# Routing tables of a two-expert layer: token weights stored in two parts, transfers gated by the rows they need, table marks in bfloat16

## The chip, the cores and the metric

The kernel runs on one core of one Trainium2 chip. The metric is the device time of one execution in microseconds (us). The core has a matrix engine (TensorE, "PE" in the profile, its weight loads "PEld"), a vector engine (VectorE, "DVE"), a scalar engine (ScalarE, "ACT"), GpSimd ("POOL") and a sync engine ("SP"). SP, ACT and POOL can each start transfers (DMAs) between the chip's memory (DRAM) and the on-chip memory; sixteen DMA engines carry them out. Engines work through their own instruction streams in order and meet only at semaphores: an instruction may wait until a semaphore has reached a number, and may raise one when it is done. A DMA raises its semaphore by 16 when it has landed.

## The reference

There are 2048 tokens of 256 numbers. A cross-attention over 1601 context rows plus the tokens themselves gives each token an update, then a mixture of experts gives it another:

```
x = x + xattn(ctx_768, layernorm(x), mask, ...)
z = layernorm(x)
probs = softmax(z @ router_w.T)                  # 8 experts
weights, indices = top_k(probs, 2)
weights = weights / (weights.sum(-1) + 1e-6)
h = silu(gate) * up,  gate, up = split(z @ w13[e])   # 512 + 512 columns
y = h @ w2[e]
x = x + sum over the 2 chosen e of weights[e] * y[e]
```

The kernel computes each expert only for the tokens that chose it. The 4096 (token, choice) rows are sorted by expert and cut into blocks of 128 rows, with room for 39 blocks (`NBLK`).

## The kernel before, in words

A prologue normalises context and tokens and forms keys, values and queries. Sixteen attention units follow (4 blocks of 512 queries times 4 heads); POOL and ACT also split the experts' weights into two parts there (`wsp_d`). After the last unit come the last four token tiles (`NF` to `NT`), then the routing tables, and then the expert blocks. The change touches the routing tables and the start and end of the expert blocks.

**Routing tables.** There are 16 token tiles of 128 tokens. The first 11 (`NA`, "part A") are routed while the last attention unit runs, the last 5 (`NR`, "part B") behind it. For each token `wd` holds its weight for each of the 8 experts. VectorE's `shares` forms it from the softmax terms `ex`; ACT then stores it beside the normalised row in `xln_d` (columns 256 to 263, line 798), in one store for all 16 tiles. `rr` is the row within a block and `blk` the block of each (token, choice). `mov` marks in which block each choice lies (32 choices x 39 blocks; `mov1`, written at line 1180, lies with `mov` in the profile's names), `ohr` marks its row (128 marks per choice), and 32 matmuls of `ohr` with `mov` (line 1491, 22 for part A and 10 for part B) give the table of token numbers. From it come `gidx` (which row of `xln_d` to fetch for each place of each block) and `sidx` (which row of `out` to add to).

**Expert blocks.** POOL fetches ("gathers") the 128 rows of a block by `gidx` into `xg` (line 555), PE transposes them (`bXe`, line 1539) and multiplies with the expert's weights (`bG`, `bU`, `bY`), and POOL adds the result into `out` by `sidx` ("scatter", line 572). A scatter waits until the one before it has landed. POOL's order is gather of block s, then scatter of block s-3. Where the block number is a constant, the gather takes its indices from a column of `gidx`; the scatter always copies its column into `ring_s` first (line 566). Steps before 5 and the last three are written out, the others are a hardware loop of two steps.

**Weight loads.** SP loads each expert's weights in two halves of 1536 KB (`load_w`, line 378). Experts 0, 1 and 5 are loaded at the end of attention, expert 2 when the last projection is done, then 4, 3, and, when the first two gathers have landed and the tables are done (`routed`), 6 and 7. `rows_out` tells POOL that all rows of `out` and `xln_d` are stored; POOL's first gather also waits for `wd_out` (the store of `wd`) and `gidx`.

The lines that order this on POOL and SP before the change:

```
pool.wait_ge(sem("gidx"), 1)
pool.wait_ge(sem("rows_out"), 1)
pool.wait_ge(sem("wd_out"), 16)
```

```
load_w(4, 0)
load_w(4, 1)
sp.wait_ge(sem("r_sh"), 4)
load_w(3, 0)
load_w(3, 1)
arrived(0)
arrived(1)
```

## Time and profile before

| | us |
|---|---|
| three runs | 1068.06 (median), 1067.65, 1069.13 |
| profiled execution | 1068.87 |
| its span (first to last instruction) | 1066.1 |
| TensorE busy in the span | 957.3 (90%) |
| VectorE busy | 711.4 (67%) |
| POOL busy | 567.5 (53%) |
| ScalarE busy | 484.2 (45%) |

The busy shares are averages over stages that differ: attention lasts to about 798, the last tiles to about 813, the routing tables to about 831, the expert blocks from 844 to the end. In the rows, times count from the span's start. The number behind a start is the duration; what stands in brackets is how long the engine sat idle before and what ended that. In a chain row the number behind the start is the length of that piece of the chain.

### The profile page before, as it was taken

To read this page: it belongs to the slowest core of one execution; us is meant where nothing else is said; L and a number is where in the kernel's file an instruction comes from. 1 tells how busy PE (TensorE), PEld (TensorE's weight loads), DVE (VectorE), ACT (ScalarE), POOL (GpSimd) and SP (SyncE) were. 2 spreads that over 40 slices of the span, in tenths; PEclk is the share of its full clock that TensorE was granted. 3 is DMA by queue.
4 is the path that set the end of the run, shared out by engine and by line. 5 is a ranking of instruction groups with operands and counts; after the bars stand their busy time and mean duration, and the time that the engine had idled before them with its cause. 6 is when DMAs were issued, how large, how long until landed. Compare 5 with 4: busy or idle time off the path is not lost.

```text
span 1066.1 us, 15449 instructions
## 1 busy us (share of the span) xinstructions
PE 957.3 (90%) x4544; PEld 622.9 (58%) x4545; DVE 711.4 (67%) x1418; ACT 484.2 (45%) x752; POOL 567.5 (53%) x437
## 2 busy tenths in 40 slices
PE   2699869999999999999999999999994299999994
PEld 1565535556555556556556656556544278888883
DVE  3889886776786776786776776776787244444542
ACT  0456625545555455555555655655552022332321
POOL 5130016776677666676766676676600145556552
PEclk9899968999999999999999999999997599999998
DMA  6010021121122221221222122121439753333332
GB/s 184 20 46 15 0 94 55 53 72 60 60 69 66 70 69 61 73 70 65 69 71 65 65 80 65 60 85 55 160 134 367 275 193 55 50 55 50 51 54 25
DMA packets 70610, 87.49 MB, mean 82 GB/s; under 512 B 12603, under 2 KB 66812, under 8 KB 68508
## 3 DMA queue, kind: packets, MB, share of 16 engines
q1 hardware_dynamic: 52046, 70.73, 18.8%
q0 software_dynamic: 7488, 10.39, 6.1%
q10 hardware_dynamic: 11022, 5.71, 1.9%
q8 instruction: 27, 0.44, 0.2%
q14 instruction: 27, 0.22, 0.1%
HBM read 50.03 MB, written 36.77 MB: 81 GB/s over the span
## 4 chain that ended last, share of the span: by engine, by line
PE 70%; DVE 6%; issue 4%; DMA 3%; ACT 2%; ACTq 0%; POOL 0%; POOLq 0%; DVEq 0%
PE bPV L1400 20%; PE bM L1320 10%; PE bS L1389 9%; PE bS L1390 8%; DVE mpart L972 2%; PE bG L1501 2%; PE bH L1518 2%; PE bY L1501 2%; PE bG L1503 2%; PE bG L1502 2%; PE bY L1503 2%; PE bY L1502 2%; PE bU L1503 2%; PE bU L1501 2%; PE bU L1502 2%
## 5 line engine op out<-in xcount | busy, mean ns | idle before, releaser
L972 DVE TENSOR_REDUCE mpart<-bM 128x1 f32<-128x464 f32 x492 | 295.4, 634 | 126.3 <-PE bM L1320 124.8
L492 POOL TENSOR_TENSOR acc_p<-acc_p,PT 128x1024 f32<-128x1024 f32 x120 | 302.6, 2521 | 104.2 <-ACT PT L751 100.7
L751 ACT ACTIVATE PT<-bS 128x1024 f32<-128x1024 f32 (+1 forms) x240 | 237.5, 997 | 199.8 <-PE bS L1390 171.4
L1400 PE MATMUL bPV<-PT,V 128*64 128x512 f32 x928 | 230.6, 604 | 0.0
L1389 PE MATMUL bS<-QQ,S 128*128 128x512 f32 x464 | 189.8, 409 | 3.2 <-ACT PT L751 0.8
L1320 PE MATMUL bM<-S,QQ 128*128 128x464 f32 x492 | 174.4, 414 | 11.5 <-DVE mpart L972 6.3
L1390 PE MATMUL bS<-QQ,S 128*128 128x512 f32 x464 | 183.8, 396 | 0.0
L1320 PEld LDWEIGHTS bM<-S,QQ 128*128 128x128 f32 x492 | 84.9, 191 | 94.9 <-DVE mpart L972 70.2
L496 POOL TENSOR_TENSOR wraw<-wraw,whi 128x256 fp32r<-128x256 f32 x96 | 85.2, 888 | 69.3 <-ACT whi L712 69.3
L1389 PEld LDWEIGHTS bS<-QQ,S 128*128 128x128 f32 x464 | 87.9, 190 | 55.0 <-issue 26.0
L1400 PEld LDWEIGHTS bPV<-PT,V 128*64 128x64 f32 x928 | 58.7, 136 | 104.4 <-issue 92.9
L1390 PEld LDWEIGHTS bS<-QQ,S 128*128 128x128 f32 x464 | 87.9, 189 | 14.2
L1004 DVE TENSOR_TENSOR acc_d<-acc_d,PT 128x1024 f32<-128x1024 f32 (+1 forms) x58 | 89.4, 1542 | 0.8
L492 POOL TENSOR_TENSOR acc_p<-PT 128x1024 f32<-128x1024 f32 x15 | 38.4, 2557 | 86.0 <-ACT PT L751 86.0
L572 POOL DMA_INDIRECT out<-ysb,ring_s x39 | 62.3, 1598 | 39.0 <-POOL ring_s L566 33.0
L712 ACT CAST whi<-wraw 128x256 fp32r<-128x256 f32 x96 | 38.5, 402 | 81.3 <-DMA wraw<-w 78.1
L1221 DVE TENSOR_TENSOR hs<-hs,bU 128x512 f32<-128x512 f32 x39 | 26.8, 688 | 64.8 <-PE bU L1503 64.8
L806 ACT CAST hTe<-bH 128x512 fp32r<-128x512 f32 x39 | 22.9, 586 | 68.3 <-PE bH L1518 68.3
L555 POOL DMA_INDIRECT xg<-xln_d,gidx x5 | 5.1, 1020 | 84.5 <-issue 75.3
L555 POOL DMA_INDIRECT xg<-xln_d,ring_g x34 | 34.3, 1009 | 27.1 <-POOL ring_g L551 25.5
L1501 PE MATMUL bY<-W,hTe 128*128 x156 | 47.2, 303 | 1.5 <-DVE hTe L1215 1.5
L818 ACT CAST xTe<-bXe 128x256 fp32r<-128x256 f32 x39 | 14.6, 373 | 68.1 <-PE bXe L1539 68.1
(232 smaller groups left out, 1480.9 us busy)
## 6 DMA issues: line engine op xcount, KB each, us to landing
W<-wsp_d SPq DMA_DIRECT2D x16, 1536.0 KB, 10.5
wraw<-w SPq DMA_DIRECT2D x96, 128.0 KB, 2.4
wsp_d<-whi SPq DMA_DIRECT2D x96, 128.0 KB, 2.4
wsp_d<-wraw SPq DMA_DIRECT2D x96, 128.0 KB, 1.7
V<-x SPq DMA_DIRECT2D x1, 2048.0 KB, 13.1
xb_d<-xbs SPq DMA_DIRECT2D x16, 128.0 KB, 1.7
x<-xb_d ACTq DMA_DIRECT2D x12, 128.0 KB, 2.0
out<-x ACTq DMA_DIRECT2D x12, 128.0 KB, 1.8
```

What stands on the lines that cost most here:

```text
L492: pool.tensor_tensor(acc_p[:], one, PT[:, q % NPT, :, :], ALU.add).then_inc(sem("z_p"), 1)
L496: pool.tensor_tensor(wraw[:, n % 2, :].bitcast(F32R), wraw[:, n % 2, :], whi[:, n % 2, :].bitcast(F32), ALU.subtract).then_inc(sem("wsplit ...
L751: act.activation(PT[:, p % NPT, 0:n, :], bS[(w.h + p) % 2][:, 0:n, :], ACT.Exp).then_inc(sem("exp"), 1)
L972: dve.tensor_reduce(mpart[:, i, g:g + 1], banks[k % len(banks)][:, 0:PIECE], AX, ALU.max)\
L1004: dve.tensor_tensor(acc_d[:, 0:m, :], one, PT[:, q % NPT, 0:m, :], ALU.add).then_inc(sem("z_d"), 1)
L1320: pe.matmul(banks[k % len(banks)][:, 0:PIECE], Q2[:, h % 2, i * P:(i + 1) * P], S2[:, h, g * PIECE:(g + 1) * PIECE], start=True, stop=True ...
L1389: pe.matmul(bS[sl][:, b, :], S1[:, h, c * P:(c + 1) * P], Q1[:, h % 2, :], start=True, stop=False)
L1390: last = pe.matmul(bS[sl][:, b, :], S2[:, h, c * P:(c + 1) * P], Q2[:, h % 2, :], start=False, stop=True)
L1400: last = pe.matmul(bPV[b * D:(b + 1) * D, 0, :], V[:, c, h * D:(h + 1) * D], PT[:, p % NPT, b, :], start=c < 2, stop=c >= NK - 2, skip_gro ...
L1501: pe.matmul(out_ap, st_hi, w[:, s, 0, lo:lo + n], start=first, stop=False)
L1502: pe.matmul(out_ap, st_lo, w[:, s, 0, lo:lo + n], start=False, stop=False)
L1503: return pe.matmul(out_ap, st_hi, w[:, s, 1, lo:lo + n], start=False, stop=last_)
```

## The change

1. `wd` is stored in two parts. ACT stores part A (11 tiles) at the end of the last attention unit and part B (5 tiles) when it is formed.
2. For part B the shares are no longer formed on VectorE alone. VectorE sums `den` (after `bst`) and takes the reciprocal (after `blk`); POOL does the six other steps (`shares_b`).
3. The first gather waits for `gidx`, for both stores of `wd` and for the rows of `xln_d`. The first scatter waits for the rows of `out` and the padding rows. The `rows_out` semaphore is gone.
4. SP marks experts 0 and 1 as arrived before it loads experts 4 and 3, and loads these only when the first two gathers have landed. Experts 6 and 7 still wait for `routed`.
5. The marks `iotb`, `til`, `rr` and `blk` are bfloat16. POOL makes one more constant (`iotb`), and VectorE waits for 7 of `consts` where it waited for 6.
6. Written-out scatters take their indices straight from `sidx`, without the copy into `ring_s`.

```diff
-        til = sb("til", [P, 2 * NT], at=t2)
+        iotb = sb("iotb", [P, P], BF16, at=t2)
+        til = sb("til", [P, 2 * NT], BF16, at=t2)
-        rr = sb("rr", [P, 2, NT], at=t2)
+        rr = sb("rr", [P, 2, NT], BF16, at=t2)
-        blk = sb("blk", [P, 2 * NT], at=t2)
+        ball = sb("ball", [P, 2 * NT], at=t2)
+        blk = sb("blk", [P, 2 * NT], BF16, at=t2)
...
-            sp.wait_ge(sem("ox"), 16 * NF)
-            sp.wait_ge(sem("ol"), 16 * NF)
-            sp.wait_ge(sem("ox_t"), 16 * QB)
-            sp.wait_ge(sem("ol_t"), 16 * QB)
-            sp.wait_ge(sem("pad_out"), 16)
-            sp.sem_inc(sem("rows_out"), 1)
+            arrived(0)
+            arrived(1)
+            for k in range(2):
+                sp.wait_ge(sem(f"g_in{k}"), 16)
+            sp.wait_ge(sem("ox_t"), 16 * QB)
             load_w(4, 0)
             load_w(4, 1)
             sp.wait_ge(sem("r_sh"), 4)
             load_w(3, 0)
             load_w(3, 1)
-            arrived(0)
-            arrived(1)
-            for k in range(2):
-                sp.wait_ge(sem(f"g_in{k}"), 16)
             sp.wait_ge(sem("routed"), 1)
+            sp.wait_ge(sem("pad_out"), 16)
...
+            def shares_b():
+                sl, n = slice(NA, NT), NR
+                pool.wait_ge(sem("den"), 1)
+                pool.tensor_scalar(den[:, sl], den[:, sl], 1e-6, 1.0, ALU.mult, ALU.add).then_inc(sem("den"), 1)
+                pool.wait_ge(sem("den"), 2)
+                pool.tensor_tensor(den[:, sl], den[:, sl], ex[:, sl, E], ALU.add).then_inc(sem("den"), 1)
+                pool.wait_ge(sem("den"), 4)
+                pool.tensor_tensor(wgt[:, 1, sl], wgt[:, 0, sl], ex[:, sl, E], ALU.mult).then_inc(sem("p_wd"), 1)
...
+                pool.tensor_tensor(wd[:, sl, :], wd[:, sl, :], rb[:, sl, :], ALU.add).then_inc(sem("wd"), 1)
+            shares_b()
+            pool.wait_ge(sem("ol"), 16 * (NT - QB))
+            pool.wait_ge(sem("ol_t"), 16 * QB)
+            pool.wait_ge(sem("wd_out"), 32)
             pool.wait_ge(sem("gidx"), 1)
-            pool.wait_ge(sem("rows_out"), 1)
-            pool.wait_ge(sem("wd_out"), 16)
...
-                held()
-                pool.tensor_copy(ring_s[:, s.par:s.par + 1], sidx[:, bass.ds(s.v, 1)]).then_inc(sem("rs"), 1)
-                pool.wait_ge(sem("rs"), s.v + 1)
+                if s.i is None:
+                    rows = sidx[:, s.v:s.v + 1]
+                else:
+                    held()
+                    pool.tensor_copy(ring_s[:, s.par:s.par + 1], sidx[:, bass.ds(s.v, 1)]).then_inc(sem("rs"), 1)
...
+            def wd_store(lo, hi, n):
+                act.wait_ge(sem("wd"), n)
+                act.dma_start(xln_d[lo * P:hi * P, DIM:DIM + E].rearrange("(t p) e -> p t e", p=P), wd[:, lo:hi, :])\
+                    .then_inc(sem("wd_out"), 16)
...
+                else:
+                    wd_store(0, NA, 1)
...
-            act.wait_ge(sem("wd"), 2)
-            act.dma_start(xln_d[:, DIM:DIM + E].rearrange("(t p) e -> p t e", p=P), wd[:]).then_inc(sem("wd_out"), 16)
+            wd_store(NA, NT, 2)
...
+            dve.wait_ge(sem("r_ex"), 2)
+            dve.tensor_reduce(den[:, B_], ex[:, B_, 0:E], AX, ALU.add).then_inc(sem("den"), 1)
             ranks(B_, bR[:, 0, 0:NR * E], 2)
...
+            dve.wait_ge(sem("den"), 3)
+            dve.reciprocal(wgt[:, 0, B_], den[:, B_]).then_inc(sem("den"), 1)
...
-            shares(B_, 2)
             rows(B_, 0)
             rows(B_, 1)
```

How instructions stand on SP at the end of its stream, before (`W<-wsp_d` is one half of an expert, here experts 2, 4, 3, then 6 and 7):

```order
L378 DMA W<-wsp_d 128x3072 [waits y_mm]
L378 DMA W<-wsp_d 128x3072
L378 DMA W<-wsp_d 128x3072 [waits ol_t,pad_out,ox_t,ox,ol]
L378 DMA W<-wsp_d 128x3072
L378 DMA W<-wsp_d 128x3072 [waits r_sh]
L378 DMA W<-wsp_d 128x3072
L378 DMA W<-wsp_d 128x3072 [waits we0,we1,routed,g_in1,g_in0]
L378 DMA W<-wsp_d 128x3072 x3
```

and in the changed kernel:

```order
L380 DMA W<-wsp_d 128x3072 [waits y_mm]
L380 DMA W<-wsp_d 128x3072
L380 DMA W<-wsp_d 128x3072 [waits we0,we1,ox_t,g_in1,g_in0]
L380 DMA W<-wsp_d 128x3072
L380 DMA W<-wsp_d 128x3072 [waits r_sh]
L380 DMA W<-wsp_d 128x3072
L380 DMA W<-wsp_d 128x3072 [waits pad_out,routed]
L380 DMA W<-wsp_d 128x3072 x3
```

The wait for the first two gathers (`g_in0`, `g_in1`) has moved from the last four loads to the last eight.

On VectorE, behind the block numbers, before:

```order
L1179 TENSOR_TENSOR blk<-blk,qb 128x32 [waits link]
L1180 TENSOR_TENSOR mov<-iot,blk 128x1248 [waits link]
L1182 TENSOR_TENSOR mov<-mov,til 128x32x39 [waits link]
L1184 TENSOR_SCALAR mov<-mov,row 128x32x39
L1058 TENSOR_REDUCE den<-ex 128x5 [waits r_ex]
L1059 SCALAR_TENSOR_TENSOR den<-den,ex 128x5 [waits link]
L1060 TENSOR_SCALAR den<-den 128x5 [waits link]
L1061 RECIPROCAL wgt<-den 128x5 [waits link]
L1062 TENSOR_TENSOR wgt<-wgt,ex 128x5 [waits link]
L1063 TENSOR_TENSOR wd<-oh,wgt 128x40 [waits link]
L1064 TENSOR_TENSOR rb<-oh,wgt 128x40 [waits link]
L1065 TENSOR_TENSOR wd<-wd,rb 128x40 [waits link]
```

and in the changed kernel (`ohr` at the end is the row marks of part B):

```order
L1211 TENSOR_TENSOR blk<-ball,qb 128x32 [waits link]
L1213 RECIPROCAL wgt<-den 128x5 [waits den,link]
L1214 TENSOR_TENSOR mov<-iotb,blk 128x1248
L1216 TENSOR_TENSOR mov<-mov,til 128x32x39 [waits link]
L1218 TENSOR_SCALAR mov<-mov,row 128x32x39
L1114 TENSOR_TENSOR ohr<-iotb,rr 128x640 x2
```

The reciprocal has moved ahead of the block marks, the sum of `den` still further ahead (behind `bst`), and the other six steps stand on POOL now, before its first gather:

```order
L539 TENSOR_SCALAR den<-den 128x5 [waits den]
L541 TENSOR_TENSOR den<-den,ex 128x5 [waits den]
L543 TENSOR_TENSOR wgt<-wgt,ex 128x5 [waits den]
L544 TENSOR_TENSOR wd<-oh,wgt 128x40
L547 TENSOR_TENSOR rb<-oh,wgt 128x40 [waits p_wd]
L550 TENSOR_TENSOR wd<-wd,rb 128x40 [waits p_wd]
L571 DMA xg<-xln_d,gidx 128x264 [waits gidx,wd_out,ol,ol_t]
```

POOL had nothing between its constants and the first gather before; now it forms `wd` there.

## Rows read from the trace of the kernel before

**Rows 1.** Windows: busy time of each engine, granted clock, DMA share, GB/s.
```profile
core 0: us, PE busy (x) PEld busy (x) DVE busy (x) ACT busy (x) POOL busy (x), PEclk, DMA share, GB/s
818.00:826.00 8.00, 1.42 (x22) 1.42 (x22) 7.35 (x22) 0.00 (x0) 0.00 (x0) 0.50 1.01 428
832.00:840.00 8.00, 0.00 (x0) 0.00 (x0) 0.00 (x0) 0.00 (x0) 0.00 (x0) 0.50 0.82 297
853.00:858.00 5.00, 5.00 (x32) 4.26 (x31) 2.16 (x7) 1.56 (x3) 0.95 (x1) 1.00 1.01 433
900.00:950.00 50.00, 48.38 (x292) 41.89 (x291) 23.52 (x59) 15.20 (x29) 28.78 (x39) 1.00 0.34 53
```

**Rows 2.** Chain that ended last, 826 to 861: start, length, what.
```profile
826.19 14.18 DMA xln_d<-wd
...
841.38 3.02 DMA xg<-xln_d,gidx
...
859.68 6.57 DMA out<-ysb,ring_s
```

**Rows 3.** Timeline of VectorE, 821 to 830: start, duration, line, operation.
```profile
821.12 1.46 DVE L1180 TENSOR_TENSOR mov<-iot,blk 128x1248 bf16<-128x1248 f32 x1
822.61 1.46 DVE L1182 TENSOR_TENSOR mov<-mov,til 128x1248 bf16<-128x1248 bf16 x1
823.99 0.54 DVE L1184 TENSOR_SCALAR mov<-mov,row 128x1248 bf16<-128x1248 bf16 x1
824.44 0.18 DVE L1058 TENSOR_REDUCE den<-ex 128x5 f32<-128x40 f32 x1
...
826.07 1.55 DVE L1084 TENSOR_TENSOR ohr<-iot,rr 128x640 bf16<-128x640 f32 x2
...
829.15 0.18 DVE L1196 TENSOR_SCALAR gidx<-tok 128x39 int32<-128x39 f32 x1
```

**Rows 4.** Timeline of PE, the matmuls of the token table.
```profile
824.58 1.61 PE L1491 MATMUL bR<-mov,ohr 128*128 128x78 bf16 x22 [7.24 <-DVE mov L1184]
827.69 0.83 PE L1491 MATMUL bR<-mov,ohr 128*128 128x78 bf16 x10 [1.50 <-DVE ohr L1084]
```

**Rows 5.** Timeline of POOL, one of its small constants.
```profile
766.06 0.28 POOL L519 TENSOR_SCALAR thr<-iot 128x16 f32<-128x16 f32 x1
```

**Rows 6.** Timeline of SP: the loads of experts 2, 4, 3, 6, 7 together.
```profile
813.35 34.56 SPq L378 DMA_DIRECT2D W<-wsp_d  x10
```

**Rows 7.** DMA issues at 813.7 to 814.2, then 846.8 to 848: last number us to landing.
```profile
W<-wsp_d SPq DMA_DIRECT2D x2, 1536.0 KB, 8.8
...
W<-wsp_d SPq DMA_DIRECT2D x2, 1536.0 KB, 16.9
```

**Rows 8.** Timeline of POOL, 842 to 870: gathers (xg) and scatters (out).
```profile
842.91 0.97 POOL L555 DMA_INDIRECT xg<-xln_d,gidx  x1 [0.30 <-issue]
...
861.63 1.01 POOL L555 DMA_INDIRECT xg<-xln_d,gidx  x1 [0.31 <-issue]
...
867.06 1.59 POOL L572 DMA_INDIRECT out<-ysb,ring_s  x1 [2.18 <-DMA out<-ysb,ring_s]
...
869.65 1.01 POOL L555 DMA_INDIRECT xg<-xln_d,ring_g  x1 [0.80 <-DVE ysb L1240]
```

**Rows 9.** DMA issues: the gather issued at 853.95, then all from 859 on.
```profile
xg<-xln_d,gidx POOLq DMA_INDIRECT x1, 7.9
...
out<-ysb,ring_s POOLq DMA_INDIRECT x39, 3.8
xg<-xln_d,ring_g POOLq DMA_INDIRECT x34, 2.8
```

**Rows 10.** Timeline of PE, transposes of gathered blocks 4 and 5.
```profile
867.04 0.38 PE L1539 MATMUL bXe<-ident,xg 128*128 128x128 f32 x2
...
872.51 0.44 PE L1539 MATMUL bXe<-ident,xg 128*128 128x128 f32 x2
```

**Rows 11.** Timeline of POOL, the last scatter but one and its index copy.
```profile
1049.83 0.18 POOL L566 COPY ring_s<-sidx 128x1 int32<-128x1 int32 x1 [2.44 <-DVE ysb L1240]
1050.83 1.57 POOL L572 DMA_INDIRECT out<-ysb,ring_s  x1 [0.82 <-POOL ring_s L566]
```

More of the change, by code:

```diff
@@ L535, in _ @@
             run_units(unit)
+            def shares_b():
[6 more added lines that the diff above has]
+                pool.tensor_tensor(wgt[:, 1, sl], wgt[:, 0, sl], ex[:, sl, E], ALU.mult).then_inc(sem("p_wd"), 1)
+                pool.tensor_tensor(wd[:, sl, :], oh[:, 0, sl, :], wgt[:, 0, sl].unsqueeze(2).to_broadcast([P, n, E]),
+                                   ALU.mult).then_inc(sem("p_wd"), 1)
+                pool.wait_ge(sem("p_wd"), 2)
+                pool.tensor_tensor(rb[:, sl, :], oh[:, 1, sl, :], wgt[:, 1, sl].unsqueeze(2).to_broadcast([P, n, E]),
+                                   ALU.mult).then_inc(sem("p_wd"), 1)
+                pool.wait_ge(sem("p_wd"), 3)
+                pool.tensor_tensor(wd[:, sl, :], wd[:, sl, :], rb[:, sl, :], ALU.add).then_inc(sem("wd"), 1)
[3 more added lines that the diff above has]
+            pool.wait_ge(sem("wd_out"), 32)
             pool.wait_ge(sem("gidx"), 1)
-            pool.wait_ge(sem("rows_out"), 1)
-            pool.wait_ge(sem("wd_out"), 16)
             def gather(s):
@@ L561, in scatter @@
                     pool.wait_ge(sem("routed"), 1)
+                    pool.wait_ge(sem("ox"), 16 * (NT - QB))
+                    pool.wait_ge(sem("ox_t"), 16 * QB)
+                    pool.wait_ge(sem("pad_out"), 16)
                 pool.wait_ge(sem("ysb"), s.v + 1)
@@ L564, in scatter @@
                     pool.wait_ge(sem(f"add{s.par}"), 16 * s.half)
[L565 to L567 removed]
+                if s.i is None:
[3 more added lines that the diff above has]
+                    pool.tensor_copy(ring_s[:, s.par:s.par + 1], sidx[:, bass.ds(s.v, 1)]).then_inc(sem("rs"), 1)
+                    pool.wait_ge(sem("rs"), s.v + 4 - RING_FROM)
+                    rows = ring_s[:, s.par:s.par + 1]
                 if not (s.i is None and s.off < 1):
@@ L571, in scatter @@
                 held()
-                pool.indirect_dma_start(out, bass.IndirectOffsetOnAxis(ap=ring_s[:, s.par:s.par + 1], axis=0),
+                pool.indirect_dma_start(out, bass.IndirectOffsetOnAxis(ap=rows, axis=0),
                                         ysb[:, s.par, :], None, compute_op=ALU.add)\
@@ L1083, in rows @@
                 m = sl.stop - sl.start
-                dve.tensor_tensor(ohr[:, k, sl, :], iot[:].unsqueeze(1).to_broadcast([P, m, P]),
+                dve.tensor_tensor(ohr[:, k, sl, :], iotb[:].unsqueeze(1).to_broadcast([P, m, P]),
                                   rr[:, k, sl].unsqueeze(2).to_broadcast([P, m, P]), ALU.is_equal)\
@@ L1177, in _ @@
             link(dve.tensor_tensor(pflat, flat, bst[:].unsqueeze(1).to_broadcast([P, R, E]), ALU.mult))
-            link(dve.tensor_reduce(blk[:], pflat, AX, ALU.add))
-            link(dve.tensor_tensor(blk[:], blk[:], qb[:].rearrange("p k t -> p (k t)"), ALU.add))
-            link(dve.tensor_tensor(mov1[:], iot[:, 0:NBLK].unsqueeze(1).to_broadcast([P, R, NBLK]),
+            link(dve.tensor_reduce(ball[:], pflat, AX, ALU.add))
+            link(dve.tensor_tensor(blk[:], ball[:], qb[:].rearrange("p k t -> p (k t)"), ALU.add))
+            dve.wait_ge(sem("den"), 3)
+            dve.reciprocal(wgt[:, 0, B_], den[:, B_]).then_inc(sem("den"), 1)
+            link(dve.tensor_tensor(mov1[:], iotb[:, 0:NBLK].unsqueeze(1).to_broadcast([P, R, NBLK]),
                                    blk[:].unsqueeze(2).to_broadcast([P, R, NBLK]), ALU.is_equal))
```

3 lines of the change are left out of this document (2 added, 1 removed).

## The prediction

> **What bounds the kernel now.** I read the page's table of slices first: TensorE is busy 9 tenths nearly everywhere and drops only around the routing tables, at 800 to 850 us. The windows then show the hole: from 832 to 840 no engine does anything, while the DMA engines are 0.82 busy [rows 1]. The chain of waits says what the hole is: the store of the token weights `wd` is issued at 826.19 and takes 14.18 us to land, and the first gather starts 1.01 us later, at 841.38, and lands after 3.02 [rows 2]. Everything else the gather needs is there long before: `gidx` is written by 829.15 + 0.18 = 829.33 [rows 3]. So some 11 us of the hole hang on one 64 KB store. Why is it slow? SP starts ten weight loads from 813.35 on [rows 6]; six of these (experts 2, 4, 3) are out before the store, the last four wait for the gathers. Six halves of 1536 KB are 9.4 MB, and at the 428 GB/s of the window 818 to 826 [rows 1] they take 22 us, from 813.4 to about 836. The store is issued in the middle and has to share all sixteen DMA engines with them. Behind the hole the expert blocks are bound by TensorE: 48.38 of 50 us busy from 900 to 950 [rows 1]. Time won ahead of the first gather is therefore won at the end, unless the blocks behind it stall.
>
> **The change part by part.**
>
> *The loads of experts 4 and 3 leave the stretch before the gather (the largest term).* When part B of `wd` is stored, only expert 2's two halves have been queued; the second one lands 8.8 us after its issue at about 813.8, so by 822.6 [rows 7]. The DMA engines are then empty. The store of part B has 640 pieces of 8 numbers where the whole had 2048. A quiet transfer of 128 rows lands in 2.8 to 3.8 us [rows 9]; I take 3, with bounds of 2.8 and of 7.9, the latter being the slowest gather in the midst of loads.
>
> *When is part B ready?* VectorE's reciprocal now comes after `blk`, at about 821.2. Its wait for POOL's two steps on `den` costs nothing: POOL has the time from about 818.5, and a small POOL instruction takes 0.28 [rows 5]. POOL's four further steps of some 0.3 to 0.35 each end at about 822.9, ACT issues at 823.1, and with 3 us the store has landed at about 826. Even at 7.9 it lands at 831.0, 3.0 behind `gidx`. Part A's store goes out at about 796.6, under the loads of experts 0 and 5; if it took all of 14.18 us, it would be there at 811. It is hidden.
>
> *`gidx` now ends the wait.* The eight steps of the shares stood between 824.44 and 826.07 [rows 3]: 1.63 us leave VectorE. Two come back ahead (a sum and a reciprocal); their successors do not wait for them, and such a successor starts about 0.1 before the end of the one ahead (824.44 against 823.99 + 0.54 [rows 3]), so I take 0.12 each, together 0.24. The row marks of part B thus start at 824.68 instead of 826.07, 1.39 earlier. TensorE's 22 matmuls move 0.24 later, to 824.82, and end at 826.43 [rows 4]; the ten others follow at about 826.5 and end at 827.35 (0.83 [rows 4]). `gidx` is ready at about 828.0 instead of 829.33. The first gather starts 1.0 behind it, as it did behind the store [rows 2]: 829.0 instead of 841.38. That is **12.4 us earlier**. Were the store at its upper bound, it would be 9.4.
>
> *The marks in bfloat16.* I cost them at nothing. The rows do not show a two-tensor instruction with all operands in two bytes. The nearest are both at 1.46: `mov<-iot,blk`, with four-byte inputs, and `mov<-mov,til`, where only the small `til` has four bytes [rows 3]. The bounds are: nothing, or half the time beyond the fixed part, as the 0.54 of the one-tensor `mov<-mov,row` on the same 1248 elements shows that a pass can be much shorter. I take nothing, since in each of these instructions one operand is a single mark repeated along the inner dimension (39 or 128 times); if the passes were halved, 1.3 us would go from the two `mov` passes ahead of TensorE's 22 matmuls, and `gidx` would be ready at about 826.7. On this the Trainium skill has two rules that pull apart. "VectorE: DVE Perf Modes" (section "The perf-mode tier table") gives a bf16 `tensor_tensor` twice the rate of an fp32 one, which would be the case of 826.7. The "Vector Engine (DVE) Microarchitecture Reference" (section 5.1) reports a two-source instruction with two-byte operands, one of which was a single element read again and again, at the plain rate, which would be the case of 828.0. No row here shows either. The extra constant on POOL delays VectorE's first routing step in the last attention unit by about 0.5; the page's slices show VectorE 7 tenths busy there, so I cost it at nothing, at most at 0.5.
>
> *The loads come back later (the price).* SP now starts eight halves, not four, when the second gather has landed. That gather starts 1.5 us after the first, as now (842.91 [rows 8]), and lands 2.8 later: 833.3. Eight halves are 12.6 MB, 29 us at 433 GB/s [rows 1], so with the tail that the last of the four has now (16.9 us to landing [rows 7], 2 to 4 more than its bytes need) the DMA engines are full from 834 to about 866. Before, they were full from 846 to about 864. Counted from the first gather, the crowded time grows from 23 to 37 us, and reaches blocks that were undisturbed. What a transfer costs in the crowd: the gather issued at 853.95 took 7.9 instead of 2.8 [rows 9], the first scatter 6.57 instead of 3.8 [rows 2, 9]. I go through it, all times of before less 12.4. The fourth block's gather (861.63 [rows 8]) starts at 849.2 and lands at 857.1; TensorE wants it at 867.04 - 12.4 = 854.6 [rows 10]: 2.5 late. The first scatter starts at 846.9 (0.4 less, no index copy) and lands at 853.5 with 6.6, or at 855.8 if a scatter pays the same 5.1 extra as a gather. The second scatter follows 0.8 later, and the fifth gather 2.6 behind that (869.65 - 867.06 [rows 8]): 856.9 to 859.2. It lands at 864.8 to 867.1, where TensorE wants it at 872.51 - 12.4 = 860.1 [rows 10]: 4.7 to 7.0 late, the earlier 2.5 included. The next gathers fall behind 866 and find TensorE already that late. TensorE cannot catch up, since it bounds the blocks. If crowding lifts a gather by only half as much (5.4), block 4 is on time and block 5 2.2 late. So the price lies between 2.2 and 7.0; I take 4.7, which goes by the two durations measured.
>
> On whether the crowd slows a gather or shuts it out, the rows say "slows": 7.9 us in a window with the DMA engines 1.01 busy [rows 1, 9]. The Trainium skill ("DMA: Bandwidth & Descriptors", section "Queues, rings and completion order") says that each DMA engine takes turns between queues packet by packet. By that rule eight loads in the queue slow a gather no more than four do, only for longer, and the trace's 7.9 agrees with taking turns.
>
> *Indices straight from `sidx`.* At the end the last scatter but one waits for its data, copies at 1049.83 (0.2 behind them) and starts at 1050.83, 0.82 behind the copy's end [rows 11]. Without the copy it starts about 0.8 behind the data, 0.4 earlier, and the last scatter waits for its landing. That is 0.4 off the end. *The order of waits on POOL* (scatters waiting for `out` rows) costs nothing: SP passes the same waits today ahead of its third load, early in the ten issues from 813.35 on [rows 6].
>
> **Sum.** -12.4 - 0.4 + 4.7 = -8.1. The profiled execution took 1068.87 with a span of 1066.1; it would be 1060.8. It lies 0.8 above the median of the runs, 1068.06, so I predict **1060.0**. The likeliest case's own range, with a price of 2.2 to 7.0, is 1057.5 to 1062.3.
>
> **The rivals.**
>
> *A. The crowd costs almost nothing.* For it: in the midst of today's crowd, from 853 to 858, TensorE is 5.00 of 5 us busy [rows 1]. Against it: block 5's gather is only just in time today (869.65 + 2.8 = 872.45, used at 872.51 [rows 8 to 10]). It would give 1068.1 - 12.8 + 0.5 = about 1055.8.
>
> *B. The bfloat16 passes do run at twice the rate*, the rest as forecast: 1.3 more, 1058.7. Against it stands the repeated mark.
>
> *C. Most of the gain goes to the crowd or to the store.* If part B's store meets a crowd it costs 3.0; if the scatters take some 9 us each in the crowd, and the gap lets TensorE's clock fall to half (it is granted 0.50 through the hole and 1.00 from 853 on [rows 1]; each matmul then takes about twice as long), the price rises from 4.7 to 9 or 10. That gives about 1065. For it: the chain of scatters, where each waits for the last. Against it: the crowd ends by 867.
>
> *D. Slower than before: gathers starve.* If the fourth block's gather, issued at 849.2 behind eight queued loads, landed only when they are through, at about 866.5 + 2.8 = 869.3, TensorE would be 14.7 late for block 4 (wanted at 854.6) and would restart at half clock; some 5 us of one block at full clock would become about 7.5, another 2.5. The sum is 12.8 - 17.2, slower by 4.4: about 1072.5. It decides from the point at which a gather takes over 15 us in the crowd. Against it: 7.9 [rows 9].
>
> *E. The change doesn't do what it says:* the first gather still comes late, as another wait (`ol_t`, `wd_out` of part A) ends it. Nothing in the rows makes these late, so it gets little; its time is about 1067, "same".
>
> **How the numbers follow.** Forecast 0.58, A 0.15, B 0.07, C 0.13, D 0.04, E 0.03. The range runs from A's time to just short of C's: 1055.5 to 1064.5, which leaves out about 2 in 10. A difference of 0.2%, 2.1 us, is about what a measurement of this kernel can tell from none. Forecast, A, B and nearly all of C are faster by more: 0.92. Within 0.2%: E and a slice of C, 0.04. Slower: D, 0.04.
>
> **What the profile after would show.** The store of part B lands in about 3 us, before `gidx`; the first gather starts at 829 and is released by VectorE's `gidx`; the `mov` passes still take 1.46; SP's eight loads start at 834; TensorE waits for the gather of block 5, and perhaps 4, for 4 to 5 us in all; block 6 and later run at today's pace; the last scatter comes 0.4 sooner behind its data. The prediction is wrong if the store is still the last to land, if the `mov` passes shrink, or if TensorE's waits in blocks 2 to 7 add up to less than 2 or more than 7.

## The result, and the profile after

| | before | after |
|---|---|---|
| median of 18 runs each, us | 1068.15 (1067.27 to 1071.3) | 1066.02 (1064.23 to 1067.99) |
| ratio after / before | | 0.9982, 95% interval 0.9976 to 0.9989 |
| profiled execution, its span | 1068.87, 1066.1 | 1065.85, 1063.3 |

The change gains 2.1 us, 0.18%, and not the 8.1 that were predicted; the time lies outside the predicted range. The first gather does start some 11 us earlier, but most of that is given back in the next forty microseconds.

**The hole is gone.** Timeline of VectorE of the kernel after, 821 to 829 (start, duration, line, operation), to be read against [rows 3]:

```profile
822.08 0.19 DVE L1213 RECIPROCAL wgt<-den 128x5 f32<-128x5 f32 x1
822.19 1.42 DVE L1214 TENSOR_TENSOR mov<-iotb,blk 128x1248 bf16<-128x1248 bf16 x1
823.64 1.56 DVE L1216 TENSOR_TENSOR mov<-mov,til 128x1248 bf16<-128x1248 bf16 x1
825.12 0.53 DVE L1218 TENSOR_SCALAR mov<-mov,row 128x1248 bf16<-128x1248 bf16 x1
825.57 1.62 DVE L1114 TENSOR_TENSOR ohr<-iotb,rr 128x640 bf16<-128x640 bf16 x2
...
828.72 0.18 DVE L1229 TENSOR_SCALAR gidx<-tok 128x39 int32<-128x39 f32 x1
```

The shares no longer stand between `mov` and `ohr`, and `gidx` is ready at 828.90. The passes on the marks take as long as before although every operand now has two bytes. POOL forms the shares beside them, and ACT's store of part B is issued at 825.80. The DMA issues from 790 to 900 give what that store and the transfers of the blocks took to land (bytes of each, last number the median):

```profile
W<-wsp_d SPq DMA_DIRECT2D x13, 1536.0 KB, 11.3
...
xg<-xln_d,gidx POOLq DMA_INDIRECT x5, 6.7
xln_d<-wd ACTq DMA_DIRECT2D x1, 44.0 KB, 15.2
out<-ysb,sidx POOLq DMA_INDIRECT x2, 10.2
xln_d<-wd ACTq DMA_DIRECT2D x1, 20.0 KB, 1.9
```

Part B (20 KB) lands in 1.9, at 827.7, ahead of `gidx`. Part A (44 KB) takes 15.2, under the loads of experts 0 and 5, and nobody waits for it. But the gathers have a median of 6.7 and the first scatters take 10.2, where the last two entries of [rows 9] have 2.8 and 3.8 (the 6.7 is the median of five, of which the first two met no crowd and took 3.1 and 2.8).

**What the blocks pay.** POOL of the kernel after, 830 to 876, the gathers (`xg`) and scatters (`out`) of the first blocks:

```profile
830.24 1.24 POOL L571 DMA_INDIRECT xg<-xln_d,gidx  x1 [4.47 <-issue]
...
842.26 0.94 POOL L571 DMA_INDIRECT xg<-xln_d,gidx  x1 [5.37 <-DVE wtab L1266]
847.72 1.64 POOL L595 DMA_INDIRECT out<-ysb,sidx  x1 [4.51 <-issue]
849.66 1.00 POOL L571 DMA_INDIRECT xg<-xln_d,gidx  x1 [0.30 <-issue]
858.66 1.60 POOL L595 DMA_INDIRECT out<-ysb,sidx  x1 [8.00 <-DMA out<-ysb,sidx]
...
861.25 1.01 POOL L571 DMA_INDIRECT xg<-xln_d,ring_g  x1 [0.79 <-POOL ring_g L567]
...
869.73 1.60 POOL L595 DMA_INDIRECT out<-ysb,ring_s  x1 [5.83 <-DMA out<-ysb,sidx]
```

The second scatter stands 8.00 us idle until the first has landed, the third another 5.83 for the second, and each gather stands behind the scatter ahead of it. On PE this arrives as waits of the transposes (the same stretch, blocks 0 to 6):

```profile
833.34 0.69 PE L1572 MATMUL bXe<-ident,xg 128*128 128x128 f32 x2 [5.26 <-DMA xg<-xln_d,gidx]
839.92 0.38 PE L1572 MATMUL bXe<-ident,xg 128*128 128x128 f32 x2
844.36 0.38 PE L1572 MATMUL bXe<-ident,xg 128*128 128x128 f32 x2
849.95 0.44 PE L1572 MATMUL bXe<-ident,xg 128*128 128x128 f32 x2 [0.58 <-DMA xg<-xln_d,gidx]
859.63 0.67 PE L1572 MATMUL bXe<-ident,xg 128*128 128x128 f32 x2 [4.43 <-DMA xg<-xln_d,gidx]
870.43 0.69 PE L1572 MATMUL bXe<-ident,xg 128*128 128x128 f32 x2 [4.17 <-DMA xg<-xln_d,ring_g]
876.65 0.38 PE L1572 MATMUL bXe<-ident,xg 128*128 128x128 f32 x2
```

The waits are 0.58, 4.43 and 4.17, together 9.18. After each long one the transposes take 0.67 or 0.69 instead of 0.38 to 0.44: the clock has fallen. The windows of the kernel after show it next to the DMA share (columns as in [rows 1]):

```profile
840.00:848.00 8.00, 7.37 (x44) 6.17 (x43) 4.38 (x11) 2.52 (x5) 1.23 (x2) 1.00 1.00 405
848.00:856.00 8.00, 6.62 (x37) 5.02 (x35) 3.21 (x7) 2.16 (x4) 2.36 (x2) 1.00 1.02 387
856.00:864.00 8.00, 4.37 (x21) 4.26 (x22) 1.14 (x4) 0.78 (x2) 2.99 (x4) 0.79 1.01 420
864.00:872.00 8.00, 3.83 (x17) 3.00 (x16) 1.83 (x4) 1.15 (x3) 1.80 (x2) 0.87 0.71 266
900.00:950.00 50.00, 48.58 (x296) 42.16 (x295) 23.80 (x59) 15.00 (x29) 28.99 (x40) 1.00 0.33 52
```

TensorE is busy half the time from 856 to 872, at a granted clock of 0.79 and 0.87, while the DMA engines are full (until 864) and then 0.71 busy: the last of the eight loads is issued at 838.3 and lands 32.7 later, at 871.0. From 900 on it runs as before.

What the lower clock costs shows in the stretches in which TensorE works through a block behind a long wait, first the two in the kernel after:

```profile
859.63:866.26 6.63, 6.63 (x30) 5.76 (x30) 1.84 (x5) 1.56 (x3) 2.02 (x4) 0.74 1.03 409
870.43:876.65 6.22, 6.22 (x31) 5.60 (x32) 1.84 (x5) 1.56 (x3) 3.22 (x5) 0.77 0.29 47
```

and the first of them in the kernel before:

```profile
867.04:872.50 5.46, 5.33 (x31) 4.20 (x29) 2.45 (x7) 1.56 (x3) 3.71 (x5) 1.00 0.31 49
```

The same work takes 6.63 instead of 5.46, and in the next block 6.22 instead of 5.09: together 2.3 us at clocks of 0.74 and 0.77.

**The account.** The start of the routing tables moves from profile to profile, also where nothing ahead of it differs (`cmp<-bL`, their first instruction here, starts between 816.67 and 819.75 in the fourteen profiles). So I split each profile at that instruction and at the transposes of block 0. "Head" is from the one to the other, "blocks" from there to the end of the span. "Blocks 0 to 8" is between their transposes.

| kernel | head | blocks 0 to 8 | blocks | median (ratio, 95%) |
|---|---|---|---|---|
| before | 27.26 | 43.97 | 221.65 | |
| after | 15.30 | 53.03 | 229.96 | 1066.02 (0.9976 to 0.9989) |
| loads moved only | 16.13 | 55.12 | 232.5 | 1067.56 (0.9979 to 1.0003) |
| marks in f32 | 15.34 | 55.33 | 232.4 | 1066.37 (0.9971 to 0.9993) |
| copied scatter indices | 15.35 | 53.12 | 230.5 | 1066.32 (0.9972 to 0.9996) |
| loads early | 25.96 | 43.32 | 220.3 | 1066.21 (0.9977 to 0.9999) |
| experts 6 and 7 late | 15.31 | 44.66 | 230.65 | 1065.55 (0.9966 to 0.9990) |
| paced halves, 1536 KB | 15.31 | 49.42 | 249.7 | 1084.87 (1.0127 to 1.0179) |
| paced pieces, 256 KB | 15.35 | 40.73 | 221.35 | 1056.73 (0.9868 to 0.9908) |
| pieces, all at once | 15.36 | 49.25 | 226.4 | 1061.84 (0.9935 to 0.9964) |
| before, pieces paced | 16.24 | 41.42 | 221.9 | 1057.54 (0.9873 to 0.9916) |
| paced, one half early | 16.44 | 41.42 | 221.6 | 1056.70 (0.9867 to 0.9908) |
| paced pieces, 128 KB | 15.32 | 41.35 | 220.0 | 1054.68 (0.9856 to 0.9906) |
| paced, POOL later | 16.07 | 41.74 | 222.2 | 1058.31 (0.9878 to 0.9924) |

For the change: -11.96 in the head, +0.85 by which its tables happened to start later, +8.31 in the blocks, together the -2.8 of the two spans. By block 8 the price is 53.03 - 43.97 = 9.06, of which 8.35 are waits (9.18 against 0.83). The remaining 0.7 is a difference of larger things: 2.3 are lost to the lower clock in blocks 4 and 5, but block 0 takes 6.58 at a clock of 0.55 where it took 7.15 at 0.50 in the kernel before, and blocks 6 and 7 together are 1.1 shorter. Two kernels with the same loads differ by up to 2.4 in "blocks" and 2.3 by block 8 (the marks in f32 against after), so a difference of 1 or 2 in one profile tells nothing by itself.

### The profile page after: what moved, and what is told of

It reads as the page before. It is cut to its first block, busy times and chain, and to the rows that moved or that the text cites. A ratio compares the mean times of both kernels' runs of the same rounds, so it can differ in the third digit from the quotient of the medians.

```text
span 1063.3 us, 15445 instructions
## 1 busy us (share of the span) xinstructions
PE 958.2 (90%) x4544; PEld 625.0 (59%) x4545; DVE 710.5 (67%) x1412; ACT 484.8 (46%) x752; POOL 571.6 (54%) x439
## 4 chain that ended last, share of the span: by engine, by line
PE 70%; DVE 7%; issue 4%; DMA 3%; ACT 2%; ACTq 0%; POOL 0%; POOLq 0%; DVEq 0%
PE bPV L1433 20%; PE bM L1353 10%; PE bS L1422 9%; PE bS L1423 8%; DVE mpart L1002 2%; PE bG L1534 2%; DMA out<-ysb,sidx 2%; PE bY L1534 2%; PE bY L1535 2%; PE bY L1536 2%; PE bH L1551 2%; PE bG L1536 2%; PE bT L1368 2%; ACT PT L780 2%; PE bG L1535 2%
## 5 line engine op out<-in xcount | busy, mean ns | idle before, releaser
L595 POOL DMA_INDIRECT out<-ysb,ring_s x34 | 54.3, 1597 | 36.2 <-POOL ring_s L588 30.4
L1534 PE MATMUL bY<-W,hTe 128*128 x156 | 48.4, 310 | 1.5 <-DVE hTe L1248 1.5
L1535 PE MATMUL bY<-W,hTe 128*128 x156 | 45.1, 289 | 0.0
L1536 PE MATMUL bY<-W,hTe 128*128 x156 | 45.0, 289 | 0.0
## 6 DMA issues: line engine op xcount, KB each, us to landing
W<-wsp_d SPq DMA_DIRECT2D x16, 1536.0 KB, 11.2
```

The costliest lines, as they stand in the source:

```text
L1534: pe.matmul(out_ap, st_hi, w[:, s, 0, lo:lo + n], start=first, stop=False)
L1535: pe.matmul(out_ap, st_lo, w[:, s, 0, lo:lo + n], start=False, stop=False)
L1536: return pe.matmul(out_ap, st_hi, w[:, s, 1, lo:lo + n], start=False, stop=last_)
```

## The experiments

**1. The loads alone.** The kernel before, with only the loads of experts 4 and 3 behind the first two gathers:

```diff
+            arrived(0)
+            arrived(1)
+            for k in range(2):
+                sp.wait_ge(sem(f"g_in{k}"), 16)
             load_w(4, 0)
             load_w(4, 1)
...
             load_w(3, 1)
-            arrived(0)
-            arrived(1)
-            for k in range(2):
-                sp.wait_ge(sem(f"g_in{k}"), 16)
```

> The kernel before, with one edit: experts 4 and 3 are loaded only when the first two gathers have landed. Theory 'crowd' (the move of the loads is the whole change: it frees the store of the token weights, and it lengthens the crowd in which each scatter takes about 10 us and waits for the last): the single store issued at 826 lands in about 3, the first transpose starts at 833 to 834, about 11 us earlier than before, and about 8 of these are lost again in blocks 4 to 6. Time about 1066, within 1 of the changed kernel. Rival 'parts' (the gain hangs on the two stores and POOL's shares): the whole store with its 2048 pieces takes over 6, the transpose starts at 836 or later, and with the same loss the time is 1068 or more.

The whole 64 KB store, issued at 826.15, lands in 3.0. The head is 11.1 shorter and block 8 comes 11.2 later behind block 0; the time is within the measurement's reach of no change. So this one move brings nearly the whole gain and the whole price. The other edits give the head 0.83 more. The theory's sizes were missed: about 8 were to be lost and the profile shows 11.2, and the time is 1.5 above the kernel after where it was to be within 1.

**2 and 3. Marks in f32; scatter indices copied.** The kernel after, with the four mark tensors back in f32, or with the copy into `ring_s` back in the written-out scatters:

```diff
-        iotb = sb("iotb", [P, P], BF16, at=t2)
+        iotb = sb("iotb", [P, P], at=t2)
...
```

> The changed kernel with the marks (iotb, til, rr, blk) back in 4-byte floats. The changed kernel's trace shows the mark passes no faster in two bytes (1.42 and 1.56 against 1.46 and 1.46), but two of POOL's small steps at 1.32 and 1.35 instead of 0.2. Theory 'the two-byte passes hold POOL off': with 4-byte marks POOL's steps fall to 0.2 to 0.4 each, the store of part B is issued about 2 us earlier (near 823.5), and since the table of indices ends the wait anyway, the time is within 0.7 of the changed kernel. Rival 'POOL is slow for another reason': its steps stay above 1.2. Rival 'two-byte marks speed something up': time 1 us or more above the changed kernel.

```diff
-                if s.i is None:
-                    rows = sidx[:, s.v:s.v + 1]
-                else:
-                    held()
-                    pool.tensor_copy(ring_s[:, s.par:s.par + 1], sidx[:, bass.ds(s.v, 1)]).then_inc(sem("rs"), 1)
...
+                held()
+                pool.tensor_copy(ring_s[:, s.par:s.par + 1], sidx[:, bass.ds(s.v, 1)]).then_inc(sem("rs"), 1)
...
```

> The changed kernel, but every scatter copies its indices into ring_s again, as before. In the changed kernel the first two scatters took 10.2 us to land, where the first of the kernel before took 6.6. Theory 'crowd' (eight loads in the queue): still about 10 for the first two, time within 0.7 of the changed kernel. Rival 'indices' (a scatter that reads its indices straight from a column of sidx lands more slowly): the first two fall to 6.6 to 7, and the time falls by 3 to 6, to about 1061.

Neither moves the time. With f32 marks the passes take 1.42, 1.56 and 1.62, to the hundredth what they take in bfloat16. Here "Vector Engine (DVE) Microarchitecture Reference" of the Trainium skill (section 5.1, two sources of two bytes, one a single element read again and again, at the plain rate) is what the trace bears out, and not the doubled rate. With copied indices the first two scatters still take 10.4 and 9.9, so the long scatters do not come from where their indices lie.

**4. The loads early again.** The kernel after, with the loads of 4 and 3 back ahead of the gathers. If the size of the store mattered, its 20 KB should land sooner than the 64 KB did.

```diff
-            arrived(0)
-            arrived(1)
-            for k in range(2):
-                sp.wait_ge(sem(f"g_in{k}"), 16)
             sp.wait_ge(sem("ox_t"), 16 * QB)
             load_w(4, 0)
...
             load_w(3, 1)
+            arrived(0)
+            arrived(1)
+            for k in range(2):
+                sp.wait_ge(sem(f"g_in{k}"), 16)
```

> The changed kernel with the loads of experts 4 and 3 back where they were, ahead of the gathers, everything else as changed (two stores of the weights, POOL's shares, waits by rows). Theory 'the load move is the change': part B's store is issued near 825 under five or six loads, takes 9 to 13 us to land, and the first transpose starts at 839 to 842; blocks 4 to 6 lose only 3 to 4: time 1063 to 1067. Rival 'the smaller store is enough' (640 pieces need a quarter of the turns): it lands in under 6, the first transpose starts at 835 or earlier, without the longer crowd, and the time is about 1060.

DMA issues from 790 to 900 of this kernel, the two parts of the store:

```profile
xln_d<-wd ACTq DMA_DIRECT2D x1, 44.0 KB, 15.1
xln_d<-wd ACTq DMA_DIRECT2D x1, 20.0 KB, 13.7
```

and of the last weight load that is queued ahead of the second one, issued at 817.13:

```profile
W<-wsp_d SPq DMA_DIRECT2D x1, 1536.0 KB, 21.1
```

13.7 us for 20 KB against 14.18 for 64 KB [rows 2]. While the loads are queued the smaller store gains next to nothing in its own time (it is issued 1.5 earlier); it is the loads that hold it. Of the six halves issued ahead of it, two have landed when it is issued. The last of the other four lands at 838.3, and the store at 838.5. In the kernel before it is 839.1 and 840.4, for part A in the kernel after 811.4 and 812.2: each such store lands 0.2 to 1.3 behind the last load that was queued ahead of it. The gathers are not held like this: the one issued at 842.26 in the kernel after lands in 7.6, with loads still landing until 871.0. Why the two differ is not shown here. The first gather starts at 839.77, TensorE waits 15.93 for it, and the blocks then run undisturbed (0.93 and 0.23 of waits). The time is that of the kernel after: the same crowd is paid ahead of block 0 or behind it.

**5. Experts 6 and 7 late.** Is it the length of the crowd? Here 4 and 3 come behind the gathers, 6 and 7 behind the result of block 8.

```diff
             sp.wait_ge(sem("pad_out"), 16)
+            sp.wait_ge(sem("ysb"), 9)
             for e in range(6, E):
```

> The changed kernel, but experts 6 and 7 are loaded only after block 8's result; experts 4 and 3 still behind the first two gathers. The crowd behind the gathers is then four loads, about 16 us (834 to 850), and a second one of four loads near 878. Theory 'the price grows with the length of the crowd': the first scatter (about 847) meets only its end and lands in 4 to 7; blocks 3 to 6 lose at most 2; the second crowd costs about what the one of the kernel before did, 3 to 6: time 1058 to 1062. Rival 'any crowd costs the same': two crowds, twice the price, 1068 or more.

The first crowd is halved and the blocks up to 8 take 44.66, 8.4 less than after. But the other four halves then make a second crowd: there the scatter behind the one at 892.90 starts only at 904.05, in the end held by that one's landing. PE also waits 3.1 at 894.29 because SP's mark that expert 2 has arrived stood behind the new wait, an artefact of my edit; by itself this costs little, since block 12's gather, issued at 895.49, lands only at about 905.0 and TensorE would have waited for it instead. From block 8 to the end this kernel takes 186.0, the kernel before 177.7: the second crowd costs 8 us and not the 3 to 6 that I expected. The time hardly moves, and my forecast missed it. Length matters for the first crowd, and a crowd costs wherever it is put.

**6 to 8. Pace or size?** The 12.6 MB can be spread over the blocks, and cut into smaller transfers. In the first of these kernels one half of 1536 KB (rows of 12 KB) is issued behind every second block's result; in the second, two pieces of 256 KB (rows of 2 KB) behind every block's; in the third the same pieces are all issued at once, where the kernel after issues its eight halves.

```diff
+            PW = 512
+            parts = [(e, half, c) for e in (3, 4, 6, 7) for half in range(2) for c in range(0, EW, PW)]
+            for n, (e, half, c) in enumerate(parts):
+                if n % 2 == 0:
+                    sp.wait_ge(sem("ysb"), 1 + 1 * (n // 2))
+                sp.dma_start(W[:, (e + SLOT) % E, half, c:c + PW].bitcast(F32), wsp_d[e, half, :, c:c + PW])\
+                    .then_inc(sem(f"we{e}"), 16)
...
```

(The first kernel has `PW = EW` and waits for `ysb` at 1 + 2n ahead of each half; the third has no wait.)

> The changed kernel with the eight halves (1536 KB each, 12 KB rows) of experts 3, 4, 6, 7 issued one at a time, one every second block's result. Each keeps the DMA engines busy for about 4 us. Theory 'the price is a chain of scatters inside one long crowd': a lone load adds at most 4 us to one scatter or gather and POOL's slack takes most of it: 1057 to 1060. Rival 'row size decides' (a large row holds up a small transfer more than its share): each of the eight loads costs TensorE 1 us or more: 1062 to 1066.

> The changed kernel with the loads of experts 3, 4, 6 and 7 cut into 48 pieces of 256 KB (512 columns), two of them issued after each block's result, over 24 blocks. Theory 'crowd': no scatter or gather takes more than about 5 us to land, TensorE does not wait for a gather behind block 0, and the 8 us lost come back: about 1058. Rival 'the loss is the order of POOL's waits or the clock, not the loads': blocks 3 to 6 still take as long as in the changed kernel, time 1065 to 1067. Rival 'price spread out': each block pays a little for its two pieces, and 24 blocks lose 0.2 or more each: 1062 to 1066.

> As e5_pace_parts (48 pieces of 256 KB, 2 KB rows), but all pieces are issued one after the other behind the gathers, without waiting for blocks. The crowd lasts as long as in the changed kernel (about 30 us). Theory 'taking turns by rows': with rows of 2 KB instead of 12 KB each turn is shorter, scatters land in 5 to 7 instead of 10, and most of the loss comes back: 1058 to 1061. Rival 'the amount in the queue decides, not the size of a row': scatters take about 10 again and the time is that of the changed kernel, 1066.

The waits of PE from 820 to 1060 in these kernels (what was waited for: us in total, times, longest), paced halves first:

```profile
PE bXe L1579 <- DMA xg<-xln_d,ring_g: 22.2, 8, 6.0
...
PE bXe L1579 <- DMA xg<-xln_d,gidx: 5.7, 2, 5.3
```

paced pieces:

```profile
PE bXe L1579 <- DMA xg<-xln_d,gidx: 5.3, 1, 5.3
...
PE bXe L1579 <- DMA xg<-xln_d,ring_g: 2.2, 3, 0.9
```

pieces all at once:

```profile
PE bXe L1574 <- DMA xg<-xln_d,gidx: 7.0, 2, 5.3
...
PE bXe L1574 <- DMA xg<-xln_d,ring_g: 4.6, 3, 2.4
```

In each, 5.3 of it is the wait for the very first gather. A single half that meets a block's transfers is enough: the gather issued at 857.97 took 8.6, and against the paced pieces PE's waits and lower clock (0.65 from 864 to 872) cost 1084.87 - 1056.73 = 28 us for eight loads, 3.5 each. That is slower than all eight in one heap, and far above both forecasts (1057 to 1060, and for the rival 1062 to 1066). With pieces the same bytes cost almost nothing: gathers have a median of 2.9 (the longest 4.5) and scatters 3.8. Their pace is lower too, 1.0 MB per two blocks where the halves come at 1.5, and no run has halves at that pace. Issued at once, the pieces leave the DMA engines just as full,

```profile
856.00:864.00 8.00, 5.99 (x35) 4.61 (x34) 2.63 (x7) 1.91 (x4) 3.40 (x6) 1.00 1.07 382
```

(a window of that kernel), but the scatters take 6.8 to 7.0 instead of 10.1 and 10.2, and 4.2 us of the time come back (1066.02 to 1061.84, just above my 1058 to 1061). Of the 9.3 between after and the paced pieces, the smaller size thus gives nearly half even in a full crowd, the pace the rest; pace without size loses. Cutting by columns makes the rows and the transfers smaller by the same factor, and no run tells these two apart. On this "DMA: Bandwidth & Descriptors" of the Trainium skill ("Queues, rings and completion order") says that an engine takes turns between queues packet by packet; by that rule what a small transfer waits for is the length of the packets ahead of its own, and the three runs agree in sign. The sizes are those measured: rows six times shorter did not make the extra six times less (with the quiet 3.8 taken off, 6.4 became 3.1).

**9 to 11. What the other edits are worth, and how far it goes.** The kernel before with the paced pieces alone; the paced pieces with the first half of expert 3 issued whole, right behind expert 2; and pieces of 128 KB (rows of 1 KB), four behind each block. The third one's edit, against the paced pieces:

```diff
-            PW = 512
+            PW = 256
...
-                if n % 2 == 0:
-                    sp.wait_ge(sem("ysb"), 1 + 1 * (n // 2))
+                if n % 4 == 0:
+                    sp.wait_ge(sem("ysb"), 1 + 1 * (n // 4))
```

> The kernel before with nothing but its loads changed: experts 3, 4, 6 and 7 in 48 pieces of 256 KB, two after each block's result, as in e5_pace_parts; one store of the weights, shares on VectorE, index copies, 4-byte marks. Theory 'all of it is the crowd, ahead of and behind the gather': the gather is released by the table near 830.3, 1 us later than in e5, and no crowd follows: 1057.5 to 1059, that is 9 to 10.5 under the kernel before. Rival 'the other edits were needed for it': above 1061.

> As e5_pace_parts, but the first half of expert 3 is loaded whole right after expert 2, in the stretch where the DMA engines are quiet (about 818 to 829), and the other 42 pieces are paced. If the store of part B (issued near 825) still lands before the table of indices (about 828.8), the first gather comes as early as in e5 and there are three blocks less of pieces: 1056 to 1057. If the store waits for the end of the load and more (as the 13.7 us behind two experts), the gather comes 1 to 4 late: 1058 to 1060.

> As e5_pace_parts, with 96 pieces of 128 KB (1 KB rows), four after each block's result. TensorE still waited 2.2 us for three gathers in e5. Theory 'shorter rows, shorter turns': these waits go, 1055 to 1056. Rival 'the number of rows costs as much': twice the rows for the same bytes, equal to e5 within 0.7 or slower: 1056.5 to 1059.

The paced pieces alone bring the kernel before to 1057.54; store, marks, waits and indices together add 0.8, too little for these intervals to tell, but the head shows it too (16.24 against 15.35). One half early puts part B's store behind a load again (4.3 to landing, at 828.8, with the load landed at 828.3; head 1.1 longer) and leaves fewer pieces for the blocks: no difference in the time. The 128 KB pieces give the lowest time of all, 1054.68, 13.9 below before in its own comparison. Gathers and scatters there, DMA issues from 870 to 1000:

```profile
W<-wsp_d SPq DMA_DIRECT2D x76, 128.0 KB, 2.5
xg<-xln_d,ring_g POOLq DMA_INDIRECT x26, 2.9
out<-ysb,ring_s POOLq DMA_INDIRECT x25, 3.9
```

and the only wait of PE for a gather behind the first is `0.7, 1, 0.7`. Its intervals with the 256 KB pieces overlap, so that it beats those is not shown; that it beats before and after is.

**12. POOL's slow steps.** In the kernel after, two of POOL's steps take 1.32 and 1.35, where equally large ones take 0.2 (POOL's timeline, 822 to 826):

```profile
822.35 1.32 POOL L543 TENSOR_TENSOR wgt<-wgt,ex 128x5 f32<-128x5 f32 x1 [2.38 <-DVE wgt L1213]
823.63 0.25 POOL L544 TENSOR_TENSOR wd<-oh,wgt 128x40 f32<-128x40 f32 x1
823.96 1.35 POOL L547 TENSOR_TENSOR rb<-oh,wgt 128x40 f32<-128x40 f32 x1
825.39 0.39 POOL L550 TENSOR_TENSOR wd<-wd,rb 128x40 f32<-128x40 f32 x1
```

Each ends about 0.1 behind the end of a `mov` pass (823.67 against 822.19 + 1.42 = 823.61; 825.31 against 823.64 + 1.56 = 825.20). With f32 marks they take the same, so two-byte operands are not the reason. The test lets POOL's last four steps wait for both `mov` passes, in the kernel with paced pieces:

```diff
                 pool.wait_ge(sem("den"), 4)
+                pool.wait_ge(sem("mov"), 2)
```

> As e5_pace_parts, but POOL's last four steps on the shares also wait for both mov passes, so that they run beside VectorE's ohr passes (0.8 each) and not beside the mov passes (1.4 to 1.6 each). Theory 'a POOL step with two inputs ends only when VectorE's running two-input pass ends': the slow steps take 0.9 or less instead of 1.32 and 1.35. Rival 'POOL is slow on these operands by itself': 1.3 again. The store moves back to about 828 and lands about 830, just behind the table of indices: time 0 to 2 above e5.

POOL's timeline of that kernel, 827 to 830:

```profile
827.40 0.65 POOL L551 TENSOR_TENSOR wgt<-wgt,ex 128x5 f32<-128x5 f32 x1 [5.72 <-DVE mov L1226]
828.02 0.83 POOL L552 TENSOR_TENSOR wd<-oh,wgt 128x40 f32<-128x40 f32 x1
828.92 0.53 POOL L555 TENSOR_TENSOR rb<-oh,wgt 128x40 f32<-128x40 f32 x1
829.54 0.27 POOL L558 TENSOR_TENSOR wd<-wd,rb 128x40 f32<-128x40 f32 x1
```

and VectorE's, 825 to 830:

```profile
825.35 1.46 DVE L1224 TENSOR_TENSOR mov<-mov,til 128x1248 bf16<-128x1248 bf16 x1
827.18 1.55 DVE L1122 TENSOR_TENSOR ohr<-iotb,rr 128x640 bf16<-128x640 bf16 x2
...
828.90 0.45 DVE L1231 TENSOR_TENSOR ecmp<-iot,bend 128x273 f32<-128x273 f32 x1
```

Now the steps meet the shorter `ohr` passes (two in 1.55, 0.82 each with a small overlap) and `ecmp`, and end at 828.05, 828.85 and 829.45, each about 0.1 behind the end of the VectorE pass that they began in (827.99, 828.73 and 829.35). In all five cases the step takes as long as what is left of that pass, whatever its own work. The step of 0.25 in the kernel after began at 823.63, at the seam between the two passes, and was not held. VectorE loses little: 1.46 and 1.55 with POOL idle or late, 1.56 and 1.62 beside it. The part-B store goes out at 829.84 and now ends the wait, hence the head of 16.07.

## Why the prediction was wrong

The step that failed is "The loads come back later (the price)". Its term was +4.7 and measured 9.06 by block 8, beyond its own upper bound of 7.0 and in the stretch given to rival C, whose conditions came true: scatters of 10.1 and 10.2 ("some 9 us each"), the clock falling behind the waits, a time of 1066 where C had about 1065. The prediction's own test, waits of 2 to 7 in blocks 2 to 7, gave 9.18. Four things inside the step were off.

- *The prices per transfer.* The scatter was sized by 6.57, a scatter that in the trace of before began at 859.68 and landed at 866, as the crowd of then ended; the upper bound added a gather's 5.1 to a quiet scatter and came to 8.9. In the full crowd it takes 10.1. Block 4's gather (the prediction's "fourth block's") was sized by 7.9, that of one alone in the crowd. Alone it still is that (6.7 to 8.1 in after and its relatives); the one issued 1.9 behind the scatter took 9.9, the next one 9.1. Whether being two at a time is what makes it longer was not tried by itself.
- *The chain.* The chain of scatter behind scatter was in the working, but priced once. Two scatters fall wholly into the crowd, so the third starts at 869.73 and block 5 is 11.8 late against the paced pieces (37.09 behind block 0 where these have 25.30) and 9.0 against before (28.06), where the working had 4.7 to 7.0.
- *The end of the crowd.* The 16.9 of [rows 7] is the median of two loads, which took 15.1 and 18.6; the working read it as the last one's. So the crowd of before ended at 865.7 and not at 864, and the new one was put at 866 where its last load landed at 871.0. (The 8.8 is such a median too, of 7.2 and 10.4: expert 2's second half landed at 824.3 in before and at 826.3 in after, not by 822.6.)
- *The clock.* TensorE's slower work behind the waits of 4.43 and 4.17 (granted 0.74 and 0.77) was given to C only. It costs 2.3 in blocks 4 and 5, of which 0.7 are left in the 9.06 for the reasons given in the account.

"Against it: the crowd ends by 867" was 4 us short (the share is still 0.71 from 864 to 872), and even 867 was no argument, since the second scatter is issued at 858.66. What was said of eight queued loads, slow no more than four but for longer, holds for a gather alone (7.6 against 7.9) and misled in the sum: the longer crowd is what caught the scatters.

The other steps, one by one:

- *First gather 12.4 earlier:* 11.96 in the head. `gidx` is ready 0.43 earlier in the profiles, 1.28 net of the 0.85 (forecast 1.33). The gather starts 1.34 behind it instead of 1.0 (see the last point). `gidx` ends the wait and the store does not, as forecast.
- *Part B's store:* 1.9 instead of 3, issued 2.7 later than forecast (825.80 against 823.1): 0.85 is the later start of the tables, and two of POOL's four steps took 1.32 and 1.35 instead of some 0.3. Both errors are hidden: it still lands 1.2 ahead of `gidx`.
- *Marks in bfloat16: nothing.* Right, and shown by experiment 2.
- *Tail, 0.4:* about 0.2. The last scatters but one and the last, in POOL's timeline of the kernel after,

```profile
1048.19 1.54 POOL L595 DMA_INDIRECT out<-ysb,sidx  x1 [3.05 <-DMA out<-ysb,sidx]
1052.78 1.54 POOL L595 DMA_INDIRECT out<-ysb,sidx  x1 [3.05 <-DMA out<-ysb,sidx]
```

each wait for the landing ahead of it and no longer for their data: the last three scatters stand 4.6 apart and form a chain of their own, which hides most of what the missing copy saves.
- *The order of waits on POOL: nothing.* It is not quite nothing. From the last release to the first gather it is 1.34 in the kernel after and 1.30 to 1.36 in nine of the ten kernels made from it, but 0.97 to 1.01 in before and the two made from that, which have the old waits. So some 0.3 of the head may go there; but the tenth kernel, that of experiment 12, has the new waits and 1.0, and no run tries them alone.
- *The extra constant: nothing.* No run shows a cost.

With the measured terms the sum reads -11.96 + 9.06 - 0.2 = -3.1; the two spans differ by -2.8 and the medians by -2.1.

## What to carry to other kernels

A wait removed by moving bulk loads is a wait moved: ask which small transfers the loads meet in their new place, whether those form a chain in which each waits for the last, and price every link by a row taken in the midst of the crowd, not at its end. Cut bulk loads that run beside gathers and scatters into small transfers with short rows, and issue a few per step of work; here that was worth five times the change itself, and either half of the advice without the other was worth less (1061.84) or made the kernel 1.5% slower than before (1084.87). A store stuck behind loads is not freed by making it smaller: it landed when they had. And where a view gives the median of two transfers, the last one took longer than it says.

## What was not expected of the hardware

- A store of 20 KB behind queued halves of 1536 KB, four of them still to land, took 13.7, one of 64 KB 14.18; with no such queue they took 1.9 and 3.0. Each landed 0.2 to 1.3 behind the last load queued ahead of it.
- One lone 1536 KB load issued beside a block's scatter and gather raised a gather from 2.9 to as much as 8.6 and cost the kernel 3.5 us on average. Two loads of 256 KB behind each block left gathers at 2.8 to 3.2 in most blocks, and at 4.5 at most.
- A POOL step with two inputs, begun within a two-input pass of VectorE, ended about 0.1 behind that pass: 1.32, 1.35, 0.65, 0.83 and 0.53 for what takes 0.20 to 0.27 elsewhere, with f32 and with bfloat16 marks.
